# A two-layer RWKV, mixture-of-experts and windowed-attention kernel: three pieces of work change engine, two filler products change place

### Which function is being tuned?

```
x  = L0_attn_x                       # 4 x 1024 tokens, 128 channels
xn = layernorm(x)
# RWKV-7: S = S*decay + (S a) b^T + v k^T per token, y = S r, two heads of 64;
# then group norm of y (gn_gamma, gn_beta), + bonus, * g, @ oW
x  = x + timemix(xn) + moe0(xn)      # 8 experts, top 2, hidden 192
xn = layernorm(x)
# 16 heads of 8 channels, window of 64 keys, softmax
x  = x + window_attention(xn) + (shared + moe1)(xn)   # 8 experts + 1 shared, hidden 512
```

### What was edited?

- In the second tile the products of width 16 are copied into `A` by VectorE (`early_level`, four predicated copies of 128x512) instead of ScalarE (`late_level`, sixteen activations of 16x128). The chunk of the first tile keeps ScalarE from width 16 on.
- Two filler products come at widths 1 and 2 of the second tile instead of one. The list of fillers is fixed, so every later slot takes a later filler and the last slot (`filler(len(fill))`) holds two fewer.
- The four 128x384 steps of the first group norm (subtract mean, scale, times `g_tok`, plus `z_add`) go from VectorE to GpSimd, as those of the second already did. The reciprocal stays on VectorE.
- The key mask of six of the eight attention duos was put into both score banks by a matmul of `fold` with `key_mask`. Now ScalarE writes it there from the new SBUF tile `mask_rows`, after it has read the last duo's scores; TensorE waits for that before it adds the scores. The first two duos keep the matmul.

```diff
+LATE_FROM = {g: 16 if GROUPS[g][0][0] == FIRST else 32 for g in GROUPS}
...
-        s += filler(1) if L < LEVELS[-1] else []
+        s += filler(2 if L in LEVELS[:2] else 1) if L < LEVELS[-1] else []
...
+                link(pool.memset(mask_rows[:], 0.0))
+                for j in range(2):
+                    link(pool.affine_select(out=mask_rows[cols(j, WIN)], ...))   # two for each half
...
-                if kind == "gn_scale" and arg[0] == len(ENDS) - 1:
+                if kind == "gn_scale":
                     for f in range(*ENDS[arg[0]]):
                         pool.wait_ge(*is_taken(f"Y{FIRST + f}"))
...
-                        if arg[0] >= (32 if g in PAST_GROUPS else 16):
+                        if arg[0] >= LATE_FROM[g]:
                             late_level(arg[0], g)
...
+                if kind == "pt" and DUOS <= arg[0] + 1 < NDUOS:
+
+                    n = arg[0]
+                    mask = mask_rows[:].rearrange("p w s -> p (w s)").unsqueeze(1).broadcast_to([P, 2, 2 * P])
+                    for i in range(2):
+                        act.wait_ge(*is_taken(f"sc{n}_{i}"))
+                        act.activation(bank(f"sc{n + 1}_{i}")[:].rearrange("p (a c) -> p a c", a=2), mask, ACT.Copy).then_inc(*makes("mask_set"))
...
-                        if 0 < arg[0] < (32 if g in PAST_GROUPS else 16):
+                        if 0 < arg[0] < LATE_FROM[g]:
                             early_level(arg[0], g)
...
-                    if p < len(ENDS) - 1:
-                        gn_apply(dve, p)
                     dve.wait_ge(*made("gn_root", p + 1))
                     dve.reciprocal(gn_rstd[:, us], gn_rstd[:, us]).then_inc(*makes("gn_scale"))
-                    if p < len(ENDS) - 1:
-                        gn_scale(dve, p)
...
                     for i in range(2):
                         wait_free(pe, f"sc{n}_{i}")
-                        mm(bank(f"sc{n}_{i}")[:], fold[:], mask[:].rearrange("p w s -> p (w s)").unsqueeze(1).broadcast_to([P, 2, 2 * P]))
+                        if b == 0:
+                            mask = key_mask_first[:].rearrange("p w s -> p (w s)").unsqueeze(1).broadcast_to([P, 2, 2 * P])
+                            mm(bank(f"sc{n}_{i}")[:], fold[:], mask)
+                        else:
+                            pe.wait_ge(*made("mask_set", 2 * (n - DUOS) + i + 1))
```

More of the change, by code:

```diff
@@ L479, in build @@
         key_mask_first = sb("key_mask_first", [P, 2, P], BF16)
+        mask_rows = sb("mask_rows", [P, 2, P], BF16)
         x_tile = sb("x_tile", [P, NC, P])
@@ L790, in attention_constants @@
                                         pattern=[[0, 2], [1, P]], channel_multiplier=-1))
+                link(pool.memset(mask_rows[:], 0.0))
+                for j in range(2):
+                    link(pool.affine_select(out=mask_rows[cols(j, WIN)], in_=mask_rows[cols(j, WIN)], compare_op=ALU.is_ge, fill=MASKED, base=WIN,
+                                            pattern=[[0, 2], [-1, P]], channel_multiplier=1))
+                    link(pool.affine_select(out=mask_rows[cols(j, WIN)], in_=mask_rows[cols(j, WIN)], compare_op=ALU.is_ge, fill=MASKED, base=-1,
+                                            pattern=[[0, 2], [1, P]], channel_multiplier=-1))
                 pool.wait_ge(packs_in["attn"], 16)
@@ L1874, in step @@
                     pe.wait_ge(*made("attention_consts", 1))
-                    mask = key_mask_first if b == 0 else key_mask
                     for i in range(2):
                         wait_free(pe, f"sc{n}_{i}")
-                        mm(bank(f"sc{n}_{i}")[:], fold[:], mask[:].rearrange("p w s -> p (w s)").unsqueeze(1).broadcast_to([P, 2, 2 * P]))
+                        if b == 0:
[3 more added lines that the diff above has]
+                            pe.wait_ge(*made("mask_set", 2 * (n - DUOS) + i + 1))
                     for u in range(QUAD):
```

### What does the profiler show before the change?

How to read it: one execution, slowest core, us unless ns; L and a number is a source line. 1 busy time by engine, 2 the same in 40 slices (tenths; PEclk the granted TensorE clock), 3 DMA queues, 4 the chain that set the end, 5 groups by cost and what they waited for, 6 DMA issues and landing times. The chain is left out here.

```text
span 310.3 us, 7544 instructions; the slowest of 8 cores (307.1 to 310.3 us)
## 1 busy us (share of the span) xinstructions
PE 278.5 (90%) x2848; PEld 226.9 (73%) x2848; DVE 181.3 (58%) x441; ACT 135.1 (44%) x329; POOL 122.9 (40%) x193
## 2 busy tenths in 40 slices
PE   6899899999988589869999998889979979999995
PEld 5433574558867477758888986768868879899994
DVE  4463666677657977244342167844965575567563
ACT  2434827358682113765223204374557333434330
POOL 7239747743747335337600000552222242423320
PEclk9999989999999999999998799999999999999999
DMA  6930000000000000000000004960000000000000
GB/s 132 315 133 0 3 1 0 3 0 3 2 0 2 0 4 3 2 2 2 2 2 2 0 2 108 299 204 2 2 1 3 0 2 0 19 2 2 1 2 17
DMA packets 3074, 9.95 MB, mean 32 GB/s; under 512 B 224, under 2 KB 1760, under 8 KB 2784
## 3 DMA queue, kind: packets, MB, share of 16 engines
q1 hardware_dynamic: 3040, 9.48, 10.6%
HBM read 9.22 MB, written 0.26 MB: 31 GB/s over the span
## 5 line engine op out<-in xcount | busy, mean ns | idle before, releaser
L1544 PE MATMUL bank<-experts,hid 128*128 128x128 f32 (+1 forms) x416 | 51.2, 287 | 4.7 <-issue 2.6
L1544 PEld LDWEIGHTS bank<-experts,hid 128*128 128x128 f32 (+1 forms) x416 | 46.8, 196 | 7.8 <-issue 6.2
L1544 PE MATMUL bank<-x_parts,F_parts 128*128 128x256 f32 (+1 forms) x270 | 51.9, 325 | 0.7 <-POOL F_parts L830 0.7
L1544 PEld LDWEIGHTS bank<-x_parts,F_parts 128*128 128x128 f32 x270 | 36.8, 189 | 6.6 <-issue 3.8
L890 POOL CAST F_parts<-mix_chain 128x512 fp32r<-128x512 f32 x12 | 7.3, 611 | 77.6 <-DMA mix_chain<-in_F 40.8
L1122 ACT ACTIVATE act<-bank 128x512 f32<-128x512 f32 x36 | 21.6, 614 | 29.4 <-PE bank L1544 29.0
L1544 PE MATMUL bank<-ra,bk 64*128 64x128 f32 (+1 forms) x292 | 21.3, 280 | 8.5 <-ACT A_layer L944 3.5
L1544 PEld LDWEIGHTS bank<-ra,bk 64*128 64x128 f32 x292 | 18.3, 186 | 10.2 <-issue 8.0
L1494 DVE SCALAR_TENSOR_TENSOR hid<-act,bank 128x512 f32<-128x512 f32 x36 | 24.4, 680 | 1.9 <-ACT act L1122 1.7
L1115 ACT ACTIVATE bk<-bank,neg_max 128x128 f32<-128x128 f32 x64 | 17.4, 383 | 15.9 <-DVE neg_max L1476 15.9
L930 ACT ACTIVATE mix_chain<-bank 128x128 f32<-128x128 f32 (+1 forms) x25 | 8.1, 341 | 28.9 <-PE bank L1544 28.9
(11 more groups left out here) (236 smaller groups left out, 580.0 us busy)
## 6 DMA issues: line engine op xcount, KB each, us to landing
experts<-in_W SPq DMA_DIRECT2D x3, 768.0 KB, 13.6
experts<-in_F SPq DMA_DIRECT2D x1, 2304.0 KB, 11.6
mix_chain<-in_F SPq DMA_DIRECT2D x1, 1024.0 KB, 8.9
pack_proj<-in_pack_proj SPq DMA_DIRECT2D x1, 804.0 KB, 9.9
xd_inv<-in_F SPq DMA_DIRECT2D x1, 768.0 KB, 7.5
x_tile<-in_x SPq DMA_DIRECT2D x2, 256.0 KB, 4.1
mix_chain<-in_F SPq DMA_DIRECT2D x1, 512.0 KB, 4.8
pack_mix<-in_pack_mix SPq DMA_DIRECT2D x1, 485.0 KB, 7.6
```

Source lines behind the costliest of these rows:

```text
L1544: return pe.matmul(dst, lhsT, rhs, start=start, stop=stop, skip_group_check=onto)
```

### How long did it take before?

| | us |
|---|---|
| median of 3 runs (lowest, highest) | 311.1 (310.88, 313.29) |
| the profiled execution, its own time | 312.04 |
| its span on the slowest core (all cores) | 310.3 (307.1 to 310.3) |
| busy: TensorE, VectorE, ScalarE, GpSimd | 278.5, 181.3, 135.1, 122.9 |
| mean of one ScalarE activation of a 128x512 bank (L1122) | 0.614 |
| idle of TensorE before its first product that needs the updated state (at 192.32) | 1.28 |

### Did it help?

About level: a run takes 0.49% less time than it did.

| | before | changed |
|---|---|---|
| median of 15 runs (lowest, highest), us | 311.85 (310.88, 313.29) | 310.59 (309.46, 311.86) |
| ratio to before, 95% interval | | 0.9951 (0.9935 to 0.9968) |
| profiled execution: slowest core (all cores), us | 310.3 (307.1 to 310.3) | 308.4 (304.0 to 308.4) |

A forecast was written before the change was run, and what follows sets the result against it. TensorE was taken to bound the attention, the VectorE and ScalarE chain the second tile's levels. The terms 2.4 + 1.0 + 1.0 - 0.4 = 4.0 us off 311.1, less a little lost elsewhere, gave 307.4 us, range 305.0 to 310.5.

The forecast's parts named there:

- The masks give back 2.4 of 3.2 us: Attention: six duos without mask products on TensorE save 3.2 us, of which 2.4 us are kept.
- the price of 0.53 us for each of six duos: Attention: time from a mask product pair's start (221.49) to the scores behind it (222.02), given back per duo.
- the allowance of 0.8 us: Attention: part of the masks' 3.2 us not counted, as ScalarE gains two copies of 0.61 us a duo.
- The mask copies in ScalarE's order make TensorE wait: Attention: copies ahead of hidden products' activations cost TensorE 1.2 us in each of six duos; 315.2 us, slower-by-over-1% chance 0.05.
- Width 16 on VectorE gives 1.0 us: Second tile, width 16: two predicated copies take 1.30 us against eight activations' 2.24; TensorE's 1.31 us wait shrinks, gaining 1.0.
- The fillers give 1.0 us: Second tile's levels: two fillers fill waits such as the 2.02 us one, worth up to 1.9 us, 1.0 taken.
- The group norm costs 0.4 us: First group norm: GpSimd steps of 0.95 us against VectorE's 0.56 delay `zT`; earlier state update leaves 0.4 us net loss.
- the 1.6 us that had been put down for the three: Forecast terms for width 16 (1.0 us), fillers (1.0 us) and group norm (0.4 us lost), taken together.

### Why the forecast of 4 us came out at 1.5

The main cause is shown: taking the mask products off TensorE moved GpSimd's split of an expert's weights (a CAST and a subtraction of 128x512) onto two VectorE steps of the second layer norm. The two engines did not run these instructions side by side: VectorE's steps took until GpSimd was done, and TensorE paid for it with a wait and then with its clock. The changed kernel takes 310.59 us, 0.9951 of the time before (0.9935 to 0.9968). With nothing added but a wait on GpSimd, so that the split of the sixth expert begins after those two steps, it takes 306.92 us, 0.985 of the time before (0.9776 to 0.9921). The forecast had been 307.4 us.

How the chain runs, in the timelines of the slowest cores: without the mask products TensorE gets through the duo 0.44 us sooner, and GpSimd, which waits for the end of a first-layer product on TensorE, comes 0.42 us sooner against VectorE. VectorE runs without a break there and gains nothing. So GpSimd starts 0.04 us after the first of the two layer-norm steps instead of 0.46 us after it. The two steps take 2.08 us together instead of 0.60, the hidden product that follows them on VectorE is late, and TensorE's 16 products that need it begin 2.77 us after the first step instead of 1.30. TensorE has waited 2.86 us for them instead of 0.96 (0.43 us of that is only that it came sooner), and the 16 products run at 1.2 GHz in part: 3.45 us instead of 2.02. Added, and less the 0.43 us that the next duo's missing masks give: 1.47 + 1.43 - 0.43 = 2.5 us, which is by how much the fourth duo comes later behind the third on these cores (13.6 us against 11.1). The mean of the eight cores is 2.9 us, since on three of them the lower clock lasts longer.

- **"The masks give back 2.4 of 3.2 us": this step failed, and it alone put the time out of the forecast.** What failed was the ground for it, that TensorE bounds the attention, so that less work on it is less time: the stretch holds a race between GpSimd, released by TensorE, and VectorE. Where 2.4 us were to be gained, the attention lost 2.9 us between the third and the fourth duo and got back 1.5 us after it. Alone on the kernel before, the mask part took 313.11 us, a ratio of 1.002 (0.9995 to 1.0045): nothing gained, or a little lost. With the mask products put back into the changed kernel it took 309.45 us, a ratio of 0.9895 against 0.9951, so 1.7 us less. With the overlap out of the way the masks do give 2.2 us from the third duo to the end, near the 2.4 us, but not by the price of 0.53 us for each of six duos: the third duo comes no sooner, since VectorE sets its time, the next four gain some 0.43 us each and the last 0.29 us (the rest lies behind its scores). That the allowance of 0.8 us covered this is luck.
- **"The mask copies in ScalarE's order make TensorE wait" was named as the way to a slower kernel.** It does not happen. In the changed kernel the activations that the hidden product needs end at 224.96 us (223.83 + 1.13), while VectorE's own earlier step runs to 225.09 and the hidden product follows right behind it. The changed kernel with the sixth expert's split held back kept every mask copy, and the late hidden product and the lower clock were gone.
- **"Width 16 on VectorE gives 1.0 us" held.** All five kernels that were run with these copies are 0.9 us shorter than the kernel before from width 8 to width 32; the two variants that lack them are at 0.0. TensorE's wait for the second batch went from 1.31 to 0.37 us.
- **"The fillers give 1.0 us" held roughly, by another way.** They did not fill the 2.02 us wait: between widths 2 and 4 it grew to 2.65 us, two batches of products stood behind it instead of one, and the clock fell behind it (granted 0.59 of full speed). Against the changed kernel with one filler at each width, they cost 1.3 us between widths 1 and 8 and returned 2.3 us between width 32 and `zT`, where two fewer were left. By the medians that kernel took 311.69 us, a ratio of 0.9974 (0.9952 to 0.9995) against 0.9951, so the two are worth about 0.7 us, which is not clear of noise.
- **"The group norm costs 0.4 us" agrees with the trace, but no run isolates it.** Steps estimated at 0.95 us took 0.83 to 1.00 us, and the `zT` transposes waited 1.32 us. VectorE's state update came in earlier, and TensorE, which had waited 1.28 us for it, no longer waits. From the means and variances of the group norm to the transposes it takes 5.74 to 5.84 us on the eight cores, 5.30 to 5.57 us before.
- **The sum.** Width 16, fillers and group norm, without the mask part, took 309.45 us, a ratio of 0.9895 (0.9863 to 0.9928), so they gained 3.3 us, more than the 1.6 us that had been put down for the three. Part of what the masks lost was made up by this surplus. Ahead of the attention, stages whose code is the same differ by up to 1.5 us from one profiled execution to another, so the surplus is not traced to a part.

What the Trainium skill states bears on the chain: its page "SBUF — State Buffer", section "SBUF: two separate sides", has VectorE and GpSimd share one pair of ports as an exclusive lock that is held for a whole instruction, wanted by a VectorE instruction in a two-port mode or with two SBUF inputs (these last only against a GpSimd instruction that reads SBUF), and the loser blocks. The trace agrees: the two layer-norm steps (SBUF to SBUF) end within 0.09 us of GpSimd's two instructions. The page also has it that the one that starts first gets the pair. The rows show VectorE's step at 223.01 and GpSimd's cast at 223.05, and it was VectorE that blocked, so starts 0.04 us apart in a trace do not tell who wins.

### What carries over to other kernels?

Less work on the engine that bounds a stretch also moves everything which that engine releases. Before counting the gain, look at what the release starts (here a GpSimd split 0.46 us behind the first of two VectorE steps) and whether the shift, here 0.42 us, brings it over something it must not meet. When a sound sum does not arrive, compare the durations of the same instruction in both traces before looking at waits: an instruction of 0.34 us that takes 1.42 us is the find. The repair may be a single wait that orders the two; here it brought the ratio from 0.995 to 0.985.

A product that is put into a wait brings its evictions and its PSUM banks along. Where the wait is for the engine that evicts, it can make the wait longer (here 2.65 us instead of 2.02), and what it gains then comes from the place that it left.

### What was not expected of the hardware?

- GpSimd's CAST and subtraction held VectorE up until their end, even where VectorE's instruction was tiny. A TENSOR_TENSOR of 128x2 took 0.56 us under GpSimd's cast and 0.16 us without it; two of 128x16 took 1.25 us under its 128x512 subtraction and 0.26 us without it. A VectorE instruction that reads PSUM ran through: the hidden product took 0.68 us beside GpSimd's cast, as it does without one. The kernel before has one such overlap, at the routing steps ahead of the third duo. Holding the split back there brought the third duo 1.0 us forward in the changed kernel and 0.6 us in the kernel before.
- A wait of 2.86 us before 16 products cost another 1.43 us in the products, since the granted clock fell to 1.2 GHz behind it. It did so on all eight cores, where the 16 products took 3.45 to 3.76 us instead of 2.02. After the wait of 0.96 us in the kernel before, and of 1.41 us in the changed kernel with the sixth expert's split held back, it did not fall on any core.
